# Renaming rows so that x and the tiles move in one DMA each, stores issued from ScalarE, epsilon folded into ScalarE's bias

## The diff under test

Rows are assigned to partitions in another way. A chunk of 1024 rows of x has partition p hold eight consecutive rows, so that a whole chunk is one DMA with 4 KB contiguous for a partition, where it was four DMAs of 512-byte pieces. Tiles of 512 rows (x, h, out) become one DMA each, in place of four; their pieces stay 512 bytes. To match, the columns of a turned slice are taken eight floats apart in the adjacency block, where 32 consecutive ones were taken, and the copies of the 512-column accumulators read every fourth float. Within an adjacency load the rows are now every second row; its pieces stay 1 KB. The stores of partial sums and of the output are issued by ACT at the same places of the schedule, where SP did it. The two small DVE steps that make and add the layernorm's epsilon for the LAST visits go to ACT: a square, and one square root per tile with the epsilon as bias. The scaling of x's row sums is folded into the operation that subtracts them.

```diff
-    adj_v = adj.rearrange("(i g h r) c -> i h r g c", g=GROUPS, h=2, r=QUAD)
-    x_v = x.rearrange("(c a s r) f -> c a r s f", a=QUADS, s=SLICES, r=QUAD)
+    adj_v = adj.rearrange("(i g r h) c -> i h r g c", g=GROUPS, h=2, r=QUAD)
+    x_v = x.rearrange("(c p s) f -> c p s f", p=P, s=SLICES)
 
     def tiled(t):
-        return t.rearrange("(i a s h r) f -> i h a r s f", a=QUADS, s=TILES, h=2, r=QUAD)
+        return t.rearrange("(i p s h) f -> i h p s f", p=P, s=TILES, h=2)
...
-        def load_x(eng, quads, c):
-            for a in quads:
-                eng.dma_start(x_raw[a * QUAD:(a + 1) * QUAD, c, :, :], x_v[c, a]).then_inc(x_loaded[c], 16)
+        def load_x(eng, c):
+            eng.dma_start(x_raw[:, c, :, :], x_v[c]).then_inc(x_loaded[c], 16)
...
-                for a in range(QUADS):
-                    sp.dma_start(tile[a * QUAD:(a + 1) * QUAD, :, :], source[i, half, a]).then_inc(loaded, 16)
+                sp.dma_start(tile[:, :, :], source[i, half]).then_inc(loaded, 16)
...
-            def store_part(e):
-                sp.wait_ge(part_summed, e + 1)
-                sp.dma_start(part_d[place(ended[FIRST][e])], part).then_inc(part_stored, 16)
...
-            def store_out(f):
-                _, i, half = visits[ended[LAST][f]]
-                sp.wait_ge(last_normed_ready, f + 1)
-                for a in range(QUADS):
-                    sp.dma_start(outt_v[i, half, a],
-                                 last_normed[f % 2][a * QUAD:(a + 1) * QUAD, :, :]).then_inc(out_stored[f % 2], 16)
...
-            load_x(sp, (0, 1), 0)
+
+            load_x(sp, 0)
...
-                s = c % 2
-                dve.wait_ge(x_loaded[c], LOAD)
-                nc.vector.tensor_reduce(x_sum[:, s, :], x_raw[:, c, :, :], AX_X, ALU.add).then_inc(x_summed, 1)
+                dve.wait_ge(x_loaded[c], 16)
+                nc.vector.tensor_reduce(x_sum[:, c % 2, :], x_raw[:, c, :, :], AX_X, ALU.add).then_inc(x_summed, 1)
                 dve.wait_ge(x_summed, c + 1)
-                nc.vector.tensor_scalar(x_sum[:, s, :], x_sum[:, s, :], -1.0 / F, None,
-                                        ALU.mult).then_inc(x_shift_ready, 1)
-                dve.wait_ge(x_shift_ready, c + 1)
-                nc.vector.tensor_tensor(x_raw[:, c, :, :], x_raw[:, c, :, :],
-                                        x_sum[:, s, :].unsqueeze(2).to_broadcast((P, SLICES, F)),
-                                        ALU.add).then_inc(x_shifted, 1)
+                nc.vector.scalar_tensor_tensor(x_raw[:, c, :, :],
+                                               x_sum[:, c % 2, :].unsqueeze(2).to_broadcast((P, SLICES, F)), -1.0 / F,
+                                               x_raw[:, c, :, :], ALU.mult, ALU.add).then_inc(x_shifted, 1)
...
-                view = adj_in[:, q % RING, :, :].rearrange("p g (s c) -> p s g c", c=QUAD)
+                view = adj_in[:, q % RING, :, :].rearrange("p g (c s) -> p s g c", c=QUAD)
                 nc.vector.transpose(turned[t][:, 0:m, :].rearrange("p s (g r) -> p s g r", r=QUAD),
                                     view[:, k * BATCH:k * BATCH + m, :, :]).then_inc(turned_ready, 1)
...
-                nc.vector.scalar_tensor_tensor(eps_all[:, bass.ts(e, TILES)], deg_root[:, :], LN_EPS, deg_root[:, :],
-                                               ALU.mult, ALU.mult).then_inc(eps_all_ready, 1)
...
-                turned_x1 = acc_sb[:, :, :].rearrange("f s (a r) -> f a s r", a=QUADS)
-                into = part.rearrange("f (a s r) -> f a s r", a=QUADS, s=TILES)
+                turned_x1 = acc_sb[:, :, :].rearrange("f s p -> f p s")
+                into = part.rearrange("f (p s) -> f p s", s=TILES)
...
-                moments(last_nat[f % 2], last_bn_ready, last_stats_ready, f)
-                d = place(ended[LAST][f]) * TILES
-                dve.wait_ge(last_stats_ready, f + 1)
                 if f > 0:
                     dve.wait_ge(last_std_ready, f)
-                nc.vector.tensor_tensor(var_eps[:, :], meanvar[:, :, 1], eps_all[:, d:d + TILES],
-                                        ALU.add).then_inc(var_eps_ready, 1)
+                moments(last_nat[f % 2], last_bn_ready, last_stats_ready, f)
...
+            def store_part(e):
+                act.wait_ge(part_summed, e + 1)
+                act.dma_start(part_d[place(ended[FIRST][e])], part).then_inc(part_stored, 16)
+
+            def store_mid(m):
+                act.wait_ge(mid_summed, m + 1)
+                act.dma_start(part_d[place(ended[MID][m])], mid_part).then_inc(mid_stored, 16)
+
+            def store_out(f):
+                _, i, half = visits[ended[LAST][f]]
+                act.wait_ge(last_normed_ready, f + 1)
+                act.dma_start(outt_v[i, half], last_normed[f % 2][:, :, :]).then_inc(out_stored[f % 2], 16)
...
-                nc.scalar.activation(acc_sb[:, :, :].rearrange("f s (a r) -> f s a r", a=QUADS),
-                                     acc[e % 2][:, :].rearrange("f (a s r) -> f s a r", a=QUADS, s=TILES),
+                nc.scalar.activation(acc_sb[:, :, :],
+                                     acc[e % 2][:, :].rearrange("f (p s) -> f s p", s=TILES),
...
+                act.wait_ge(deg_shift, e + 1)
+                nc.scalar.activation(eps_all[:, bass.ts(e, TILES)], deg_root[:, :], ACT.Square,
+                                     scale=math.sqrt(LN_EPS)).then_inc(eps_all_ready, 1)
...
-                nc.scalar.copy(last_acc[f % 2][:, :, :].rearrange("f s (a r) -> f s a r", a=QUADS),
-                               acc[bank(ended[LAST][f])][:, :].rearrange("f (a s r) -> f s a r", a=QUADS,
-                                                                         s=TILES)).then_inc(last_copied, 1)
+                nc.scalar.copy(last_acc[f % 2][:, :, :],
+                               acc[bank(ended[LAST][f])][:, :].rearrange("f (p s) -> f s p", s=TILES)).then_inc(last_copied, 1)
...
-                act.wait_ge(var_eps_ready, f + 1)
+                act.wait_ge(last_stats_ready, f + 1)
+                if f == 0:
+                    act.wait_ge(eps_all_ready, BLOCKS)
                 if f > 0:
                     act.wait_ge(last_rstd_ready, f)
-                nc.scalar.activation(std[:, :], var_eps[:, :], ACT.Sqrt).then_inc(last_std_ready, 1)
+                for t in range(TILES):
+                    d = place(ended[LAST][f]) * TILES + t
+                    last = nc.scalar.activation(std[:, t:t + 1], meanvar[:, t, 1:2], ACT.Sqrt, bias=eps_all[:, d:d + 1])
+                last.then_inc(last_std_ready, 1)
...
-            load_x(act, (2, 3), 0)
+                for e in due(FIRST, n, STORE_PART):
+                    store_part(e)
+                for m in due(MID, n, MID_STORE):
+                    store_mid(m)
+                for f in due(LAST, n, LAST_STORE):
+                    store_out(f)
```

More of the change, by code:

```diff
@@ L1 @@
+import math
 from contextlib import ExitStack
@@ L225, in bass_adj_resnorm @@
         meanvar = sb("meanvar", [P, TILES, 2])
-        var_eps = sb("var_eps", [P, TILES])
         bn = sb("bn", [P, TILES, 6])
@@ L265, in bass_adj_resnorm @@
         x_summed = sem("x_summed")
-        x_shift_ready = sem("x_shift_ready")
         x_shifted = sem("x_shifted")
@@ L314, in bass_adj_resnorm @@
         last_stats_ready = sem("last_stats_ready")
-        var_eps_ready = sem("var_eps_ready")
         last_std_ready = sem("last_std_ready")
@@ L364, in load_mid @@
                 sp.dma_start(mid_part, part_d[place(v)]).then_inc(mid_loaded, 16)
-            def store_mid(m):
-                sp.wait_ge(mid_summed, m + 1)
-                sp.dma_start(part_d[place(ended[MID][m])], mid_part).then_inc(mid_stored, 16)
             def load_part(f):
@@ L397, in beside @@
                             load_mid(m)
-                for e in due(FIRST, n, STORE_PART):
-                    store_part(e)
                 for e in due(FIRST, n, LOAD_H):
@@ L402, in beside @@
                         load_h(e + 1)
-                for m in due(MID, n, MID_STORE):
-                    store_mid(m)
                 for m in due(MID, n, MID_NEXT):
@@ L413, in beside @@
                         load_part(f + PARTS)
-                for f in due(LAST, n, LAST_STORE):
-                    store_out(f)
-            load_x(sp, (0, 1), 0)
+            load_x(sp, 0)
             load_adj(sp, (0, 1), 0)
@@ L420, in _ @@
             sp.dma_start(b_sb[:, :], b.rearrange("(a n) -> a n", a=1).to_broadcast((P, F))).then_inc(const_loaded, 16)
-            load_x(sp, range(QUADS), 1)
+            load_x(sp, 1)
             load_adj(sp, (0, 1), 1)
-            load_x(sp, range(QUADS), 2)
+            load_x(sp, 2)
             load_adj(sp, (0, 1), 2)
-            load_x(sp, range(QUADS), 3)
+            load_x(sp, 3)
             for n in range(END):
@@ L432, in _ @@
                     if q + 1 < CHUNKS:
-                        load_x(sp, range(QUADS), q + 1)
+                        load_x(sp, q + 1)
```

(10 more changed lines are left out.)

## What the kernel has to compute

```python
# x, h: (8192, 128)   adj: (8192, 8192), symmetric   W: (128, 128)   b: (128,)   all float32
def layernorm(x, eps=1e-05):
    return (x - mean(x, -1)) / sqrt(var(x, -1) + eps)

x = layernorm(x + 0.9 * (adj @ x) + 0.1 * h)
d_inv = 1.0 / (sqrt(sum(adj, axis=1)) + 1e-8)
lap = adj * d_inv[:, None] * d_inv[None, :]
x = layernorm(x + lap @ (x @ W + b))
```

## Where the time went without the edit

| | |
|---|---|
| time, median of 3 | 1697.15 us |
| the profiled execution's own time | 1696.13 us |
| its span | 1694.3 us, 17261 instructions |
| PE busy | 1591.3 us (94%) |
| DVE busy | 1268.8 us (75%) |
| POOL busy | 1190.0 us (70%) |
| ACT busy | 726.3 us (43%) |
| DMA | 450.09 MB, mean 266 GB/s |
| x_raw loads issued by SP | 30 of 128.0 KB, 11.0 us to landing |
| out stores issued by SP | 64 of 64.0 KB, 8.1 us to landing |
| chain that ended last, by engine | PE 72%, DVE 10%, DMA 7%, SP's queue 7% |

### One profiled run, no edit

How to read it: one execution, slowest core, us unless ns; L and a number is a source line. 1 busy time by engine, 2 the same in 40 slices (tenths; PEclk the granted TensorE clock), 3 DMA queues, 4 the chain that set the end, 5 groups by cost and what they waited for, 6 DMA issues and landing times.

```text
span 1694.3 us, 17261 instructions
## 1 busy us (share of the span) xinstructions
PE 1591.3 (94%) x5984; PEld 1103.2 (65%) x5984; DVE 1268.8 (75%) x1401; ACT 726.3 (43%) x1034; POOL 1190.0 (70%) x424
## 2 busy tenths in 40 slices
PE   3789899999999999999999999999999999998886
PEld 1456567677777777777767766777776767665553
DVE  5989988888776666656596767767766767888877
ACT  2345545444444443433353434434333434545444
POOL 3788778777777666656576868776766767886664
PEclk9899999999999999999999999999999999999999
DMA  9999999999999999999999999999999999999994
GB/s 235 242 289 294 310 305 310 296 284 289 263 282 252 246 241 249 228 229 231 214 270 269 292 257 299 266 295 243 287 252 243 278 272 266 322 325 275 269 255 105
DMA packets 466038, 450.09 MB, mean 266 GB/s; under 512 B 17184, under 2 KB 459808, under 8 KB 465952
## 3 DMA queue, kind: packets, MB, share of 16 engines
q1 hardware_dynamic: 254208, 238.99, 57.9%
q10 hardware_dynamic: 211744, 210.00, 49.0%
HBM read 438.44 MB, written 10.49 MB: 265 GB/s over the span
## 4 chain that ended last, share of the span: by engine, by line
PE 72%; DVE 10%; DMA 7%; SPq 7%; issue 3%; ACT 1%; POOLq 0%; POOL 0%; ACTq 0%; DVEq 0%
PE acc L831 33%; PE acc L822 20%; PE acc L843 16%; DMA adj_in<-in_adj_dram 7%; DVE turned L472 5%; SPq L328 3%; DVE eps_all L494 2%; SPq L333 2%; SPq L386 1%; DMA x_raw<-in_x_dram 1%; PE nat L876 1%; DVE bn L499 1%; SPq L380 1%; ACT high L623 1%; DVE turned_ps L477 1%
## 5 line engine op out<-in xcount | busy, mean ns | idle before, releaser
L758 POOL TENSOR_TENSOR low<-turned,high 128x1024 fp32r<-128x1024 f32 (+1 forms) x400 | 1173.7, 2949 | 453.9 <-ACT high L623 452.3
L472 DVE STREAM_TRANSPOSE turned<-adj_in 128x1536 f32<-128x1536 f32 (+1 forms) x400 | 814.5, 2036 | 331.3 <-PE acc L843 293.8
L623 ACT CAST high<-turned 128x1024 fp32r<-128x1024 f32 (+1 forms) x400 | 506.0, 1265 | 837.5 <-PE acc L831 483.9
L831 PE MATMUL acc<-high,x_split 128*128 128x512 f32 x1728 | 601.0, 463 | 4.5 <-ACT high L623 4.2
L831 PEld LDWEIGHTS acc<-high,x_split 128*128 128x128 f32 x1728 | 330.9, 193 | 211.8 <-issue 104.0
L831 PE MATMUL acc<-high,y_split 128*128 128x512 f32 x1344 | 426.0, 425 | 0.8 <-ACT high L623 0.8
L822 PE MATMUL acc<-turned,x_full 128*128 128x512 f32 x576 | 304.0, 610 | 84.2 <-DVE turned L472 84.2
L831 PEld LDWEIGHTS acc<-high,y_split 128*128 128x128 f32 x1344 | 251.9, 188 | 105.3 <-issue 43.5
L843 PE MATMUL acc<-low,x_split 128*128 128x512 f32 x864 | 282.3, 393 | 0.7 <-POOL low L758 0.7
L822 PE MATMUL acc<-turned,y_full 128*128 128x512 f32 x448 | 228.9, 592 | 3.3 <-DVE turned L472 3.3
L843 PE MATMUL acc<-low,y_split 128*128 128x512 f32 x672 | 226.9, 392 | 0.0
(11 more groups left out here) (61 smaller groups left out, 413.3 us busy)
## 6 DMA issues: line engine op xcount, KB each, us to landing
adj_in<-in_adj_dram SPq DMA_DIRECT2D x400, 512.0 KB, 8.9
adj_in<-in_adj_dram ACTq DMA_DIRECT2D x400, 512.0 KB, 10.9
resid<-in_x_dram SPq DMA_DIRECT2D x64, 64.0 KB, 9.0
h_in<-in_L_gnn_h_dram SPq DMA_DIRECT2D x64, 64.0 KB, 7.6
part_scratch<-h_in SPq DMA_DIRECT2D x16, 256.0 KB, 10.2
part_in<-part_scratch SPq DMA_DIRECT2D x16, 256.0 KB, 14.9
out_dram<-normed SPq DMA_DIRECT2D x64, 64.0 KB, 8.1
x_raw<-in_x_dram SPq DMA_DIRECT2D x30, 128.0 KB, 11.0
```

The costliest lines, as they stand in the source:

```text
L472: nc.vector.transpose(turned[t][:, 0:m, :].rearrange("p s (g r) -> p s g r", r=QUAD), view[:, k * BATCH:k * BATCH + m, :, :]).then_inc(tur ...
L623: nc.scalar.copy(high[:, n % HIGHS, parts, :], turned[t][:, 1:1 + parts.stop, :]).then_inc(high_ready, 1)
L758: nc.gpsimd.tensor_tensor(low[t][:, 1:1 + parts.stop, :], turned[t][:, 1:1 + parts.stop, :], high[:, n % HIGHS, parts, :].bitcast(F32), AL ...
L831: last = nc.tensor.matmul(to, split[:, k * SPLITS + s, u, :], high[:, n % HIGHS, s, :], start=False, stop=False)
```

## A guess before measuring

The prediction took TensorE to bound the long middle and transfers the start, with gains at the two ends: 10 + 4 + 11 + 5 - 3 = 27 us, to 1670 us, range 1642 to 1712.

## Timing with the edit

Slower: a run takes 13.9% more time than it did.

The changed kernel takes 1927.59 us (1927.04 to 1928.92), against 1694.30 us for the one before in runs of both: a ratio of 1.139, with a 95% interval of 1.136 to 1.142. It is 233 us slower.

The account below looks back on a forecast made before the run.

Parts of the forecast that it names:

- the strided read as free: Transposes reading every eighth float: held to cost nothing, likelier than not, so no term for them in the sum.
- the strongest way to the slower side: Transposes reading every eighth float might be slow; half speed would end above 2200 us; chance of slower 0.23.
- The 814 us: Time the prediction gave for the transposes on DVE in the kernel before the change.
- The prediction's other price: Transpose reads 20% slower: about 160 us more DVE work, mostly showing in 144 one-target pairs, near 1760 us.
- The long middle: In 400:800 TensorE is the bound, so work taken from other engines gains next to nothing, perhaps 5 us.
- The start: First 85 us, transfers the limit: 4 KB pieces of x lift about 240 to 275 GB/s, gaining 10 us.
- The scaling of x's sums: At the start, 2.14 us each on DVE falls away, partly on the path: 4 us gained.
- The epsilon steps: Two small steps leave DVE: 11 us back from the LAST visits' additions, 5 us from the 40 us of eps_all.
- the term of the end: LAST visits: 16 var_eps additions hold DVE 33 us in all, delaying transposes and TensorE; about a third returns, 11 us.
- the 5 us of the middle: The 40 us of eps_all leave DVE, hidden behind TensorE but for 5 us gained.
- The accumulator copies: Strided copies cost some tenths of a us and stores on ACT an issue each; together 3 us given back.
- The sum of the rest: All forecast gains less what is given back, the strided read counted as free: 27 us, to 1670 us.

## Review

### Why the prediction was wrong

**The main cause: transposes that read every eighth float take 1.76 times as long.** With the new rows a VectorE transpose takes its 32 columns eight floats apart. The 128x2048 form took 4.10 us for 2.30, the 128x1536 form 3.12 for 1.77, the 128x512 form 1.14 for 0.68. Over the 600 transposes that is 719 us more for VectorE, which had 425 us of idle time in its span (1694.3 - 1268.8). It became the bound, busy 98%, and TensorE waited for it. With this one line alone in the kernel before, the time was 2012.6 us (ratio 1.188); with everything else of the change and the old line it was 1658.8 us (ratio 0.979). The two runs settle it from both sides. The second of these kernels, the changed one with its transposes reading contiguously again, is called the contiguous kernel below.

**Taking the strided read as free was the step that failed.** The prediction put it at nothing in its sum. It named it as the strongest way to the slower side and priced it about right: "reads of half the speed would end above 2200 us". At 0.57 of the speed the line alone gave 2013 us. That price is found by adding: VectorE's 1269 us plus 719 is 1988, near the 2013 measured, and with half the speed it would be 1269 + 951 = 2220. (The 814 us that the prediction names leave out the 128x512 form, another 136.6 us, which reads the same way.)

But it held that a free read was "likelier than not", with nothing behind it but that no row of before shows a strided read of this size, and gave slower a chance of 0.23. The absence of a row should have left that open and the range wide: the transposes cost 951 us (814.5 + 136.6) and the engine's idle time is 425, so by this estimate any factor above about 1.45 makes VectorE the bound of the whole. Even that is too kind. In a kernel whose transposes read at 1, 2, 4 and 8 floats from one pair of batches to the next, they took 339 us more in all, a factor of 1.36, and it ended at 1799 us in its one run, 104 us later than the kernel before. (The prediction's other price, 1760 us for reads 20% slower, no run tested.)

A page tells more of such reads: the Trainium skill, page SBUF — State Buffer, section "Door 1: The DMA port swizzle", says that SBUF is read in lines of 16 bytes and that each access which crosses to a new line pays a penalty. By that rule a read every 32 bytes pays each time, and the runs agree: with 4, 8, 16 and 32 bytes from float to float the 128x1536 transpose took 1.78, 1.77, 2.97 and 3.11 us. The page also puts the free distance for float32 at 4; measured, 2 is free and 4 is not, and the measurement decides.

**The long middle: right that it gains little while TensorE is the bound, but the change moved the bound.** In the contiguous kernel TensorE is busy in all 400 us of 400:800, as before. In the changed one it did 1375 matmuls there in place of 1556.

**The start: x in one DMA a chunk gains, as forecast.** 10 us were forecast for loading x in 4 KB pieces, on the reading that the transfers were the limit there at 241 GB/s. That rate alone did not show it, as 400:800, with TensorE the bound, moved 249. The test did: the contiguous kernel with x in 512-byte pieces and four DMAs a chunk again had a ratio of 0.988 for 0.979, which is 15 us (the times themselves are 8 us apart), with 234 GB/s in place of 273 in the first 60 us, and by 160 us it was 39 matmuls behind, some 10 us of work. Whether the size of the pieces or the number of DMAs did it was not separated.

**The scaling of x's sums: 4 us forecast, no gain in VectorE's time.** The small step took 2.14 us and the subtraction 1.23, together 3.36 us a chunk; the fused operation takes 3.66. Its first two instances, with GpSimd idle, took 1.22 us and later ones up to 4.49. In the contiguous kernel:

```profile
68.92 3.48 POOL L748 TENSOR_TENSOR low<-turned,high 128x1536 fp32r<-128x1536 f32 x1 [0.67 <-ACT high L588]
68.98 4.50 DVE L422 SCALAR_TENSOR_TENSOR x_raw<-x_sum,x_raw 128x1024 f32<-128x1024 f32 x1
```

VectorE's operation starts 0.06 us after GpSimd's and ends 1.08 us after GpSimd's end, and 1.08 us is where all six of the eight end that ran beside a GpSimd subtraction, here and in the changed kernel, though they started 0.06 to 0.77 us after it. So the operation stood still until GpSimd was done. The small step before it had taken 0.17 us twice, with GpSimd idle, and had ended 0.03 to 0.04 us after GpSimd's operation the other six times: its time was that wait and not its own work, so removing the step handed the wait to the next. What this did to the end time alone no run isolates. The Trainium skill, page SBUF — State Buffer, section "SBUF: two separate sides", names this: a VectorE operation with two SBUF inputs and a GpSimd operation that reads SBUF share a port pair that one holds for a whole instruction. The row agrees.

**The epsilon steps: right mechanism, but the middle hides them less than forecast.** Each held VectorE for 2.1 to 2.5 us on average for four elements, and only while GpSimd was at work: 26 of the 32 ended 0.02 to 0.03 us after a GpSimd operation, and the other six took 0.13 to 0.16 us. About a third of the 33 us in the last visits, 11 us, was forecast to come back, and of the 40 us before them 5, the rest being hidden behind TensorE. With both steps back on VectorE and nothing else, the contiguous kernel rose from a ratio of 0.979 to 0.995, which is 28 us (the times themselves are 23 us apart). By its trace it was 50 matmuls, some 13 us, behind at 1500 us, 42 of them lost between 120 and 1500 us, and lost about 10 us more in the last visits. So the term of the end was about right, and the mis-sized one is the 5 us of the middle, which was about 11 us. The loss came in 120:400 (29 matmuls) and 800:1200 (15), and hardly in 400:800 (1), where TensorE had no idle time and four of the six steps met no GpSimd operation. On ScalarE the wait really went away: the 64 square roots with the epsilon as bias took 0.28 to 0.30 us each and the 16 squares 0.21 us, whatever GpSimd did.

**The accumulator copies: 3 us given back was forecast, for them and the stores.** ScalarE reading every fourth float of PSUM took 0.695 and 0.589 us where it took 0.692 and 0.587. What cost was the sum on VectorE that reads the turned tile from SBUF at 512 bytes from float to float: 1.05 us for 0.67, 14 times, 5 us of VectorE's time. The stores' issues on ScalarE and the single DMAs of the 512-row tiles were not isolated by a run.

**The sum of the rest, 27 us forecast, was 36 us measured** (1694.9 to 1658.8 us, the ratio's interval giving 31 to 42). The line with the strided read cost 269 us on top.

### What to carry to other kernels

A rename of rows changes the reads that follow it: list every access whose innermost distance changes, multiply the time of a float32 transpose by 1.7 to 1.8 where its SBUF reads come to lie 16 or 32 bytes apart, and compare with that engine's idle time, pair by pair and not over the whole span. By the durations at 8 bytes, an arrangement that leaves two floats from read to read would have kept full speed here. A tiny VectorE operation that shows 2 to 3 us may be waiting for GpSimd: look in the timeline whether it ends with GpSimd's operation. If it does, moving it to ScalarE frees the time, while fusing it into another two-input VectorE operation only hands the wait on.

### What the runs showed that was not expected

- The cost of a strided SBUF read is nearly all one step: the 128x2048 transpose took 2.29 us at 4 bytes from float to float, 2.30 at 8, 3.88 at 16 and 4.09 at 32, or 1.12 and 1.89 ns an element at 4 and 16 bytes.
- Contention is not what makes it slow: the first strided transpose of the changed kernel, at 19.3 us, took 2.94 us with GpSimd busy for less than 2 us beside it, against 1.74 us at least and 1.77 on average contiguous; and distances of 2 and 4 floats in turn, in one kernel among the same traffic, took 1.77 and 2.97 us in the 128x1536 form.
- ScalarE reading PSUM 16 bytes apart lost nothing (0.589 us for 0.587 over 512 elements).
- The two kinds of 128x4 epsilon operation on VectorE, 16 of each, are worth 23 to 28 us of the end time here, about a third of the 73 us that they held the engine, and about half of it in the middle, where TensorE had looked like the bound.
- VectorE's idle time over the span is no reserve: 339 us more of transposes, in every other pair of batches, cost 104 us of the end time though VectorE had 425 us idle.
